# Three pairs of layer norms moved into the query iterations, and one wait shortened

**Profiler page.** How to read it: one execution, slowest core, us unless ns; L and a number is a source line. 1 busy time by engine, 2 the same in 40 slices (tenths; PEclk the granted TensorE clock), 3 DMA queues, 4 the chain that set the end, 5 groups by cost and what they waited for, 6 DMA issues and landing times. The chain is left out here.

```text
span 676.9 us, 12722 instructions; the slowest of 8 cores (672.7 to 676.9 us)
## 1 busy us (share of the span) xinstructions
PE 591.9 (87%) x4079; PEld 463.8 (69%) x4079; DVE 527.2 (78%) x1493; ACT 378.8 (56%) x733; POOL 463.2 (68%) x563
## 2 busy tenths in 40 slices
PE   5999999999997999999999999769899878827577
PEld 4765556565664887887877887668888877405567
DVE  3777877777767888888888888949988854589964
ACT  3575576676755556556566556547787642123331
POOL 3357666667556889999999999833887633257770
PEclk9999999999999899999999999989999998555656
DMA  7300000000002111100512101000000000000000
GB/s 217 89 2 1 2 0 2 1 1 1 2 0 67 33 31 46 51 32 32 139 65 63 33 33 31 1 1 1 1 2 1 1 2 1 0 1 1 5 5 9
DMA packets 12593, 17.12 MB, mean 25 GB/s; under 512 B 2112, under 2 KB 9200, under 8 KB 12400
## 3 DMA queue, kind: packets, MB, share of 16 engines
q1 hardware_dynamic: 12528, 16.32, 8.4%
HBM read 15.92 MB, written 0.33 MB: 24 GB/s over the span
## 5 line engine op out<-in xcount | busy, mean ns | idle before, releaser
L1071 POOL TENSOR_TENSOR qry_weigh<-qry_qf,qry_ksb 128x512 f32<-128x512 f32 x64 | 97.2, 1519 | 0.7 <-issue 0.5
L1120 ACT ACTIVATE qry_qf<-qry_qf 128x512 f32<-128x512 f32 x64 | 40.2, 628 | 86.1 <-DVE qry_qf L1000 86.1
L533 POOL TENSOR_TENSOR key_half<-key_sq 128x256 f32<-128x256 f32 x64 | 46.9, 732 | 58.7 <-ACT key_sq L771 58.7
L1228 PEld LDWEIGHTS mid_O<-w_G,qry_qnT 128*128 128x128 f32 x512 | 61.8, 191 | 4.6 <-ACT qry_qnT L1145 1.9
L1075 POOL TENSOR_TENSOR qry_wsum<-qry_weigh 128x256 f32<-128x256 f32 x64 | 59.9, 936 | 6.5 <-DVE qry_den L1007 1.6
L1228 PE MATMUL mid_O<-w_G,qry_qnT 128*128 128x128 f32 x512 | 62.6, 275 | 1.5 <-ACT qry_qnT L1145 1.5
L667 PE MATMUL mid_E<-key_arg,w_h 128*128 128x512 f32 x128 | 60.0, 592 | 0.0
L379 DVE TENSOR_REDUCE key_rmax<-mid_D 128x1 f32<-128x512 f32 x64 | 43.9, 686 | 17.4 <-PE mid_D L91 17.4
L1063 POOL TENSOR_TENSOR qry_shift<-qry_sq 128x256 f32<-128x256 f32 x64 | 47.0, 734 | 13.4 <-ACT qry_sq L1114 13.4
L1012 DVE SCALAR_TENSOR_TENSOR qry_qn<-qry_qf,qry_den 128x1024 f32<-128x1024 f32 x32 | 51.6, 1612 | 1.1
L396 DVE TENSOR_TENSOR key_arg<-mid_D,key_diag 128x512 f32<-128x512 f32 x64 | 44.3, 692 | 2.2
(11 more groups left out here) (307 smaller groups left out, 1775.1 us busy)
## 6 DMA issues: line engine op xcount, KB each, us to landing
qry_ksb<-ks_rows SPq DMA_DIRECT2D x16, 512.0 KB, 4.1
w_wq<-in_L_ffn_w_q SPq DMA_DIRECT2D x1, 1024.0 KB, 11.4
w_x<-in_L_attn_x SPq DMA_DIRECT2D x1, 768.0 KB, 11.5
w_G<-in_L_attn_Wk SPq DMA_DIRECT2D x1, 512.0 KB, 4.3
w_G<-in_L_attn_Wq SPq DMA_DIRECT2D x1, 512.0 KB, 6.6
w_G<-in_L_attn_Wv SPq DMA_DIRECT2D x1, 512.0 KB, 10.8
w_G<-in_L_attn_Wo SPq DMA_DIRECT2D x1, 512.0 KB, 12.5
w_down<-in_L_ffn_down_embed SPq DMA_DIRECT2D x1, 512.0 KB, 10.3
```

The source lines that it names most:

```text
L533: nc.gpsimd.tensor_tensor(half[:, u, :, :], heads[:, :, 0:DH // 2], heads[:, :, DH // 2:DH], ADD).then_inc(sq_halved, 1)
L1071: nc.gpsimd.tensor_tensor(weigh[:, cols], qf[:, n % 3, cols], ksb[:, b % 2, cols], MUL).then_inc(weighed, 1)
L1228: last = nc.tensor.matmul(pO[:, 0, 0:D], qnT[:, p, :], kv[:, b, p, :], start=(p == 0), stop=(p == PAIRS - 1))
```

**Starting point.**

| | before |
|---|---|
| median of 3 runs | 677.85 us |
| profiled execution, its own time | 678.67 us |
| its span on the slowest core (7) | 676.9 us |
| spans of the 8 cores | 672.7 to 676.9 us |
| mean granted TensorE clock, die 0 / die 1 | 0.918 / 0.919 |
| TensorE matmul busy | 591.9 us (87%) |
| VectorE busy | 527.2 us (78%) |
| GpSimd busy | 463.2 us (68%) |
| ScalarE busy | 378.8 us (56%) |

**Reference program.**

```python
num = jnp.einsum('bnhm,bhmd->bnhd', qf, kv)
den = jnp.einsum('bnhm,bhm->bnh', qf, jnp.sum(kf, axis=1))
attn_out = jnp.einsum('bnhd,hdo->bno', num / den[..., None], Wo)
out1 = _layernorm(x + attn_out, ln1_g, ln1_b)      # the norm that is moved
h = jax.nn.elu(out1 @ W1 + b1)
ffn_out = h @ W2 + b2
return _layernorm(out1 + ffn_out, ln2_g, ln2_b)
```

**Patch.** The three norms that stood behind the query iterations are issued at the ends of query iterations 14, 20 and 26 by VectorE. TensorE's first feed-forward transpose waits for `arg_ready` 63 where it waited for 64. A wait for 64 is added ahead of the first weight transposes into bank D1 (`k == 1`), two iterations later.

```diff
 # ffn_stage, vector
-        for b in range(AHEAD):
-            normalise_x1(b)
-        return body, last
+        return body, last, normalise_x1
 ...
 # ffn_stage, tensor, turn_first
                 if b == 0:
-                    pe.wait_ge(queries["arg_ready"], 2 * TILES)
+                    pe.wait_ge(queries["arg_ready"], 2 * TILES - 1)
                 turn(0, b, pA)
 ...
 # ffn_stage, tensor, body: weights
+                if k == 1:
+                    pe.wait_ge(queries["arg_ready"], 2 * TILES)
                 wait_free(pe, w_kept, k)
 ...
 # attention_phase
+        NORMED_IN = (14, 20, 26)
 ...
+            feed_forward, last, normalise_x1 = ffn["vector"](dve)
             for step in its(0, TILES):
                 queries(*step)
-            feed_forward, last = ffn["vector"](dve)
+                if step[0] in NORMED_IN:
+                    normalise_x1(NORMED_IN.index(step[0]))
```

**Predicted.** The first large feed-forward matmul was taken to be bound by GpSimd's subtraction: 1.5 us gained less 0.3 us for the pairs is 1.2 us, giving 676.6 us, or 676.4 with a share of the clock gain; range 674.5 to 678.3.

**After the run.**

| | before | after |
|---|---|---|
| median of 6 runs | 677.85 us | 680.14 us |
| lowest to highest | 677.37 to 677.95 | 679.28 to 681.20 |
| profiled execution, its own time | 678.67 us | 680.51 us |
| its span on the slowest core | 676.9 us (core 7) | 678.7 us (core 0) |
| spans of the 8 cores | 672.7 to 676.9 | 674.8 to 678.7 |

The kernel is 0.36% slower, 2.3 us; 676.4 us was forecast. Some executions of any of these kernels, none of the six above, run several per cent longer with the cores of a die at a lower granted clock; the ratios to before leave them out.

A forecast was written before the change was run, and what follows sets the result against it.

The forecast's parts named there:

- the clock: TensorE's clock fall right after the two gaps before feed-forward may be avoided: up to 1.7 us gain, or come elsewhere.
- the gaps close: Start of feed-forward: TensorE's 3.31 us wait for six norms closes, and GpSimd's 1.55 us wait for VectorE vanishes.
- most of each pair is taken up: Query iterations: VectorE's idle 0.82 and 0.49 us absorb most of each 1.0 us norm pair; 0.3 us lost in all.
- lock-out of GpSimd: Query loop: the norms lock GpSimd out, no slack, each pair costs its 1.0 us; slower had chance 0.12.
- the subtraction and everything behind it come about 1.5 us earlier: Start of feed-forward: GpSimd's 1.55 us wait vanishes, so its subtraction and all after come about 1.5 us earlier.
- the worst case: Whole kernel: pairs cost 3.0 us, 1.5 us gained, another clock fall costs 1.7 us: 681 us, or 679.3 without the fall.

**Why the prediction was wrong.**

The forecast was a gain of 1.2 us and 676.4 us. The kernel took 680.14 us, 2.3 us more than before. The main cause is two costs of about the same size. First, three pairs of norms, moved into query iterations that were taken to have room for them, each lengthened the query loop by about 0.52 us: 1.55 us in all on cores of equal clock, 1.17 us on the mean of the cores. Second, TensorE ran longer at half clock (1.2 GHz of 2.4) at the start of the feed-forward part, which cost 1.5 us on the mean of the cores. Only 0.6 us of the forecast gain came against them: 1.17 + 1.51 - 0.61, and -0.12 in the rest, are the 1.95 us between the traces; the medians differ by 2.3. Against the forecast sum, the pairs cost 1.25 us more, the gain was 0.9 us less, and the clock, for which 0.2 us of gain were counted, took 1.5 us.

**Right: the gaps close.** It was said that TensorE's 3.31 us of waiting for the six norms vanish but do not bound what follows, and that GpSimd's 1.55 us of waiting for VectorE vanish too, so that GpSimd's first subtraction starts about 1.5 us earlier. It starts 1.67 us earlier. That the figure comes so near is partly luck: of GpSimd's operations in between, one became 0.87 us longer and one 0.99 us shorter, as they met other operations of VectorE, and the two nearly cancel.

**Failed: "most of each pair is taken up".** This step carried the sum. It was read from two idle times of VectorE, 0.82 and 0.49 us in the two iterations shown, and charged 0.3 us for three pairs; they cost 1.55 us, nearly all of their own time (0.61 us for the pair shown). The pairs stand in front of that idle time, at the end of the iteration before, not in it. Between lie a division of VectorE and a product of GpSimd that hinder each other: the one that starts first runs at its own speed, and the other is stretched. Shifted by 0.50 us, VectorE lost the first place; its division took 2.08 us instead of 1.34, which ate the idle 0.82 us, and the pair's own time remained. With copies of the pairs added to the kernel before, and nothing else changed, the loop grew by 1.5 us as well (the total by a ratio of 1.0009, 0.9997 to 1.0020, as less half clock fell on the first matmuls there). With the pairs moved into the idle time itself, between the second maximum and the second offset, the loop was 0.2 us longer than before instead of 1.55, and that kernel's ratio to before was 0.9991 (0.9980 to 1.0001) where the changed one had 1.0036. The forecast had named lock-out of GpSimd as the strongest way to a slower kernel, at 1.0 us for each pair; it was VectorE that was held up, and at half that price.

**Mis-sized: "the subtraction and everything behind it come about 1.5 us earlier".** Its start did, its end came 0.6 us earlier. The saving moved VectorE's division forward too, by 0.16 us more than the subtraction, so that it starts 0.01 us ahead of it instead of 0.15 us behind, and the subtraction takes 1.80 us instead of 0.72. Where the division came 0.14 us behind, in a kernel that differed in one wait of TensorE, the subtraction took 0.72 us and the first large matmul came 1.68 us earlier. The term was right in the waiting time and left out the neighbour on the other engine.

**Wrong way round: the clock.** It was called possible that a shorter gap of TensorE avoids the half clock, for up to 1.7 us of gain; 0.2 us of that stood in the forecast, a loss only in the worst case. With the first gap closed the second was longer, 4.82 us of idle TensorE instead of 3.85 (about 2.3 on cores whose clock had already fallen once), and the half clock grew from 3.4 or 6.8 us to 6.8 or 10.2 us. With idle transposes in that gap the clock stayed full on all cores, the first group of matmuls to the second took 5.76 us instead of 8.39, and the kernel came to 0.9988 (0.9978 to 0.9999) of before. So the price is shown, and that filling TensorE's idle gap takes the half clock away. What decides its length is not. With the pairs in VectorE's idle time the first gap was closed just as well, and on two cores the same 4.82 us of idle TensorE went with only 3.4 us of half clock; that kernel's mean from the first group to the second was 7.35 us, 0.5 us more than before and not 1.5. With the wait of TensorE's first feed-forward transposes put back to `arg_ready` 64, the half clock came ahead of the matmuls on all 8 cores, 5.76 us, ratio 0.9996; but the same wait beside pairs in the idle time did not: 7.2 to 7.3 us on seven of eight. Cores that ran the same program differed by 1.5 us in this stretch in the kernel before. Over its six executions the changed kernel's granted clock, as the mean of 8 cores, was 0.916 to 0.919, against 0.919 in the profiled execution of before; so the profiled one is no stray. But how far the clock's 1.5 us belong to this change, and not to where each kernel's gaps happen to fall, stays open. All six variants came to between 0.9988 and 1.0009 of before, also those with the full 1.55 us in the loop.

The shortened wait itself brought nothing: with it TensorE's first transposes start 2.4 us earlier than with the wait at 64 (1.66 us ahead of the last argument instead of 0.75 us behind it). On cores at full clock ScalarE's copies of what they made then started 0.8 us earlier (2.80 us behind the last argument instead of 3.62), but the first large matmuls waited for GpSimd all the same. With the pairs in the idle time, the stretch to those matmuls was 9.58 us with either wait on all cores but one.

The Trainium skill's page "SBUF — State Buffer", section "Who interferes with whom", states that a VectorE instruction with two SBUF inputs contends with a GpSimd instruction that reads SBUF for one pair of ports, that the second to start is blocked, and that "issue order, not op shape, decides who blocks". The traces agree: the same two operations took 1.34 and 2.25 us in one order and 2.08 and 1.29 us in the other, and a division that started 0.01 us ahead of the subtraction instead of 0.15 us behind it cost the subtraction 1.08 us.

**What to carry to other kernels.**

Idle time of an engine is room only for work that stands in it: work placed ahead of it shifts all that lies between, and where two engines hinder each other, a shift of 0.1 to 0.5 us can change which of them pays, for about as much as the idle time held. Before moving an operation, look at what starts within some tenths of a microsecond of its new neighbours on the other engine. And a gap closed on TensorE ahead of another gap did not raise its clock here; ask what the idle stretch in front of the next large matmuls becomes, and take its price as a range: behind the same 4.82 us of idle TensorE the half clock lasted 3.4, 6.8 or 10.2 us, by core and kernel.

**What the runs showed of the hardware.**

The half clock can help. With TensorE's first feed-forward transposes held back until VectorE had read both banks, it fell at 433 to 440 us and slowed one group of TensorE's matmuls (line 1228) from 2.05 to 2.62 us, and thereby set a division of VectorE 0.14 us behind a subtraction of GpSimd instead of on top of it, so that the next matmuls came 1.07 us earlier (8.51 against 9.58 us). In that same kernel, where none fell on the first large matmuls, seven of eight cores had a further half clock at 546 to 552 us, and the stretch to the end was 1.4 us longer. This is no rule: with idle transposes in TensorE's gap none fell on the first large matmuls either, and none came at 546 us.
